# Two products of the quantised feed-forward loop move from POOL to DVE, and a tile's chain spans one round less

## The diff under test

POOL's loop over the tiles is removed; DVE does both products itself. It rounds tile n-1 (before: n-2) and masks tile n at the end of the same round. TensorE transposes tile n-2 and projects tile n-3, and ScalarE makes `magic` of tile n, after the copy of tile n-2, in round n.

```diff
--- before.py
+++ after.py
@@ -1430,18 +1430,6 @@
                     pool.wait_ge(x_rounded, k - 1)
                     q = blocks(xunit[:, k - 2, :])
                     nc.gpsimd.tensor_tensor(q, q, spread(xscale[:, k - 2, :]), ALU.mult).then_inc(xq_ready, 1)
-            for n in range(NT + 2):
-                if n < NT:
-                    pool.wait_ge(inv_ready, n + 1)
-                    nc.gpsimd.tensor_tensor(blocks(unit[:, n % LAG, :]), blocks(h[:, n % 2, :]), spread(inv[:, n % 2, :]),
-                                            ALU.mult).then_inc(unit_ready, 1)
-                if n >= 2:
-                    m = n - 2
-                    pool.wait_ge(rounded, m + 1)
-                    if m >= 2:
-                        pool.wait_ge(h_turned, m - 1)
-                    nc.gpsimd.tensor_tensor(blocks(hq[:, m % 2, :]), blocks(unit[:, m % LAG, :]), spread(scale[:, m % LAG, :]),
-                                            ALU.mult).then_inc(hq_ready, 1)
 
         @block.tensor
         def _(pe):
@@ -1479,13 +1467,13 @@
                 ins.then_inc(down, 1)
 
             turn_in(0)
-            for n in range(NT + 4):
+            for n in range(NT + 3):
                 if n < NT:
                     up(n)
-                if n >= 4:
-                    project(n - 4)
-                if 3 <= n < NT + 3:
-                    turn(n - 3)
+                if n >= 3:
+                    project(n - 3)
+                if 2 <= n < NT + 2:
+                    turn(n - 2)
                 if n % GROUP == 0 and n // GROUP + 1 < NG:
                     turn_in(n // GROUP + 1)
 
@@ -1504,24 +1492,23 @@
                     act.wait_ge(x_rounded, k - 1)
                 nc.scalar.activation(xmagic[:, k % 2, :], xexp[:, k % 2, :], ACT.Relu, bias=minus_round[:], scale=ROUND).then_inc(x_magic, 1)
             x_in(0)
-            for n in range(NT + 4):
+            for n in range(NT + 3):
                 if n < NT:
                     act.wait_ge(gated, n + 1)
                     if n >= 2:
                         act.wait_ge(made, n - 1)
                     nc.scalar.activation(act_g[:, n % 2, :], ps_g[:, n % 2, 0:I_], ACT.Silu).then_inc(silu_ready, 1)
-                if 1 <= n < NT + 1:
-                    m = n - 1
-                    act.wait_ge(masked, m + 1)
-                    if m >= 2:
-                        act.wait_ge(rounded, m - 1)
-                    nc.scalar.activation(magic[:, m % 2, :], exponent[:, m % 2, :], ACT.Relu, bias=minus_round[:], scale=ROUND).then_inc(magic_ready, 1)
-                if 3 <= n < NT + 3:
-                    m = n - 3
+                if 2 <= n < NT + 2:
+                    m = n - 2
                     act.wait_ge(h_turned, m + 1)
                     if m >= 2:
                         act.wait_ge(down, m - 1)
                     nc.scalar.activation(hqT[:, m % 2, :, :].rearrange("p c k -> p (c k)"), ps_t[:, 0:IP], ACT.Copy).then_inc(h_stored, 1)
+                if n < NT:
+                    act.wait_ge(masked, n + 1)
+                    if n >= 2:
+                        act.wait_ge(rounded, n - 1)
+                    nc.scalar.activation(magic[:, n % 2, :], exponent[:, n % 2, :], ACT.Relu, bias=minus_round[:], scale=ROUND).then_inc(magic_ready, 1)
                 if n % GROUP == 0 and n // GROUP + 1 < NG:
                     x_in(n // GROUP + 1)
 
@@ -1553,46 +1540,53 @@
                                                    ALU.subtract).then_inc(x_rounded, 1)
             dve.wait_ge(padded, 2)
 
-            for n in range(NT + 5):
-                now, before, rounding = n < NT, 1 <= n < NT + 1, 2 <= n < NT + 2
+            for n in range(NT + 4):
+                now, rounding = n < NT, 1 <= n < NT + 1
                 hn = h[:, n % 2, :]
-                m, r = n - 1, n - 2
+                r = n - 1
                 if now:
                     dve.wait_ge(silu_ready, n + 1)
-                    if n >= 2:
-                        dve.wait_ge(unit_ready, n - 1)
                     nc.vector.tensor_tensor(hn[:, 0:I_], act_g[:, n % 2, :], ps_u[:, n % 2, 0:I_], ALU.mult).then_inc(made, 1)
-                if before:
-                    dve.wait_ge(unit_ready, m + 1)
-                    if m >= 2:
-                        dve.wait_ge(magic_ready, m - 1)
-                    nc.vector.tensor_scalar(exponent[:, m % 2, :].bitcast(I32), unit[:, m % LAG, :].bitcast(I32), EXPONENT, None,
-                                            ALU.bitwise_and).then_inc(masked, 1)
+                if rounding:
+                    dve.wait_ge(magic_ready, r + 1)
+                    link.issue(nc.vector.scalar_tensor_tensor(unit[:, r % LAG, :], magic[:, r % 2, :], ROUND, unit[:, r % LAG, :], ALU.add, ALU.add))
+                at_sum = link.count
                 if now:
                     dve.wait_ge(made, n + 1)
                     link.issue(nc.vector.tensor_reduce(amax[:, n % 2, :], blocks(hn), AX, ALU.max, apply_absolute_value=True))
                 at_amax = link.count
                 if rounding:
-                    dve.wait_ge(magic_ready, r + 1)
-                    link.issue(nc.vector.scalar_tensor_tensor(unit[:, r % LAG, :], magic[:, r % 2, :], ROUND, unit[:, r % LAG, :], ALU.add, ALU.add))
+                    dve.wait_ge(chain, at_sum)
+                    nc.vector.scalar_tensor_tensor(unit[:, r % LAG, :], magic[:, r % 2, :], ROUND, unit[:, r % LAG, :], ALU.add,
+                                                   ALU.subtract).then_inc(rounded, 1)
                 if now:
+                    dve.wait_ge(chain, at_amax)
                     if n >= LAG:
                         dve.wait_ge(hq_ready, n - LAG + 1)
-                    dve.wait_ge(chain, at_amax)
                     link(nc.vector.tensor_scalar(scale[:, n % LAG, :], amax[:, n % 2, :], SIXTH, 1e-12, ALU.mult, ALU.max))
                     link.issue(nc.vector.reciprocal(inv[:, n % 2, :], scale[:, n % LAG, :]))
                 at_inverse = link.count
                 if rounding:
-                    link.settle()
-                    nc.vector.scalar_tensor_tensor(unit[:, r % LAG, :], magic[:, r % 2, :], ROUND, unit[:, r % LAG, :], ALU.add,
-                                                   ALU.subtract).then_inc(rounded, 1)
+                    dve.wait_ge(rounded, r + 1)
+                    if r >= 2:
+                        dve.wait_ge(h_turned, r - 1)
+                    nc.vector.tensor_tensor(blocks(hq[:, r % 2, :]), blocks(unit[:, r % LAG, :]), spread(scale[:, r % LAG, :]),
+                                            ALU.mult).then_inc(hq_ready, 1)
                 if now:
                     dve.wait_ge(chain, at_inverse)
                     nc.vector.tensor_scalar(inv[:, n % 2, :], inv[:, n % 2, :], MINUS, None, ALU.mult).then_inc(inv_ready, 1)
-                if n >= 5:
-                    m = n - 5
+                if n >= 4:
+                    m = n - 4
                     dve.wait_ge(down, m + 1)
                     nc.vector.tensor_tensor(g.x[:, m, :], ps_y[:, m % 2, 0:D], g.x[:, m, :], ALU.add).then_inc(added, 1)
+                if now:
+                    dve.wait_ge(inv_ready, n + 1)
+                    nc.vector.tensor_tensor(blocks(unit[:, n % LAG, :]), blocks(hn), spread(inv[:, n % 2, :]), ALU.mult).then_inc(unit_ready, 1)
+                    dve.wait_ge(unit_ready, n + 1)
+                    if n >= 2:
+                        dve.wait_ge(magic_ready, n - 1)
+                    nc.vector.tensor_scalar(exponent[:, n % 2, :].bitcast(I32), unit[:, n % LAG, :].bitcast(I32), EXPONENT, None,
+                                            ALU.bitwise_and).then_inc(masked, 1)
 
 
 DH_, HK_, HV_ = 4, 32, 64
```

## What the kernel has to compute

```python
def fp4_quant_dequant(x):                     # along the last dim, BLOCK = 16
    xb = x.reshape(shape[:-1] + (shape[-1] // BLOCK, BLOCK))
    scale = jnp.max(jnp.abs(xb), axis=-1, keepdims=True) / 6.0
    scale = jnp.maximum(scale, jnp.float32(1e-12))
    xn = xb / scale
    idx = jnp.searchsorted(_MID, jnp.abs(xn))
    q = _GRID[idx] * jnp.sign(xn) * scale
    return q.reshape(shape)

def fp4_linear(x, w):
    return jnp.einsum('bsk,nk->bsn', fp4_quant_dequant(x), fp4_quant_dequant(w))

gate = fp4_linear(x, w_gate)
y = fp4_linear(x, w_up)
h = silu(gate) * y
return fp4_linear(h, w_down)
...
x = x + _L1_ffn_ref(_layernorm(x, axis=-1), L1_ffn_w_gate, L1_ffn_w_up, L1_ffn_w_down)
x = x + _L1_attn_b_ref(...)
x = x + _L1_ffn_ref(_layernorm(x, axis=-1), L1_ffn_w_gate, L1_ffn_w_up, L1_ffn_w_down)
```

## The kernel as it stood

| what | value |
|---|---|
| median of 3 runs | 1460.89 us (1452.16 to 1462.39) |
| profiled execution | 1456.0 us, its span 1454.3 us |
| DVE busy, whole span | 797.1 us (55%) |
| PE busy, whole span | 1029.8 us (71%) |
| ACT busy, POOL busy, whole span | 505.0 us (35%), 490.8 us (34%) |
| first feed-forward loop, first gated product to last addition | 872.53 to 943.31 us of the span |
| second loop, the same | 1380.72 to 1451.48 us of the span |
| both loops' stretches (872.5 to 945, 1380.7 to 1454.3): DVE, PE, ACT, POOL busy | 114.4, 93.8, 49.2, 54.2 of 146.1 us |

### Profiler output for the unedited kernel

One profiled execution on the slowest core, in us unless ns is written; L12 is line 12 of the kernel. 1 busy time (PEld: TensorE's weight loads), 2 busy tenths in 40 slices (PEclk: granted clock), 3 DMA queues, 4 the chain that ended last, 5 costly groups with the idle time before them and its releaser, 6 DMA issues. The chain is left out here.

```text
span 1454.3 us, 19327 instructions
## 1 busy us (share of the span) xinstructions
PE 1029.8 (71%) x6125; PEld 790.0 (54%) x6125; DVE 797.1 (55%) x2093; ACT 505.0 (35%) x1205; POOL 490.8 (34%) x756
## 2 busy tenths in 40 slices
PE   3189999973947899886494726655257999894366
PEld 3057777762735677675273624423037888783244
DVE  6823232234447567554447578778723644426887
ACT  2145544421423766673142423237100111012232
POOL 2312222213633223221362033320455554603333
PEclk8679999985979999997696969868557999895697
DMA  2090000010110000000111000000032233110000
GB/s 65 27 281 2 1 1 2 1 30 22 48 44 1 1 1 1 1 1 30 41 47 42 1 1 1 0 1 0 23 87 64 64 96 95 50 34 0 1 8 22
DMA packets 80194, 45.01 MB, mean 31 GB/s; under 512 B 29984, under 2 KB 73248, under 8 KB 79968
## 3 DMA queue, kind: packets, MB, share of 16 engines
q1 hardware_dynamic: 77152, 37.75, 9.6%
q0 software_dynamic: 2944, 6.04, 1.7%
HBM read 31.27 MB, written 12.49 MB: 30 GB/s over the span
## 5 line engine op out<-in xcount | busy, mean ns | idle before, releaser
L823 POOL TENSOR_SCALAR_AFFINE_SELECT cha_pr<-cha_pr 128x256 f32<-128x256 f32 x128 | 52.5, 411 | 171.9 <-ACT cha_pr L971 171.9
L1213 POOL TENSOR_TENSOR at_qkT<-at_part 128x512 f32<-128x512 f32 x48 | 60.9, 1270 | 143.7 <-DVE at_part L1280 143.7
L1017 DVE RECIPROCAL cha_rden<-cha_ps_o 128x4 f32<-128x4 f32 x64 | 11.7, 183 | 157.6 <-PE cha_ps_o L888 157.6
L1308 DVE TENSOR_REDUCE at_negm<-at_ps_s 128x1 f32<-128x256 f32 (+1 forms) x144 | 45.9, 360 | 79.6 <-PE at_ps_s L1159 74.3
L1238 ACT ACTIVATE at_pr<-at_ps_s,at_negm 128x256 f32<-128x256 f32 (+1 forms) x144 | 60.1, 424 | 78.1 <-DVE at_negm L1308 58.4
L971 ACT ACTIVATE cha_pr<-cha_ps_s 128x384 f32<-128x384 f32 x128 | 62.3, 487 | 48.5 <-PE cha_ps_s L870 48.4
L2007 PEld LDWEIGHTS dlr_ps_x<-dlr_inverse,dlr_LTm 128*128 128x128 f32 x384 | 56.9, 229 | 30.3 <-DMA dlr_inverse<-inverse_planes 23.0
L2007 PE MATMUL dlr_ps_x<-dlr_inverse,dlr_LTm 128*128 128x128 f32 x384 | 59.2, 315 | 18.6 <-DMA dlr_inverse<-inverse_planes 18.6
L2179 DVE TENSOR_TENSOR dlr_inverse<-dlr_ps_m,dlr_inverse 128x512 f32<-128x512 f32 x32 | 22.0, 689 | 85.0 <-PE dlr_ps_m L2022 84.9
L1155 PE MATMUL at_ps_s<-at_qkT 128*128 128x256 f32 (+1 forms) x288 | 67.7, 345 | 0.0
L886 PE MATMUL cha_ps_o<-cha_V,cha_pr 128*128 128x128 f32 x256 | 63.5, 330 | 2.2 <-POOL cha_pr L823 2.2
(11 more groups left out here) (432 smaller groups left out, 2998.1 us busy)
## 6 DMA issues: line engine op xcount, KB each, us to landing
dlr_inverse<-inverse_planes SPq DMA_DIRECT2D x32, 256.0 KB, 4.1
dlr_spread<-decay_rows SPq DMA_DIRECT2D x16, 256.0 KB, 4.4
lt_planes<-all_xnT SPq DMA_DIRECT2D x16, 256.0 KB, 5.2
early_W<-in_L_ffn_W SPq DMA_DIRECT2D x1, 2048.0 KB, 11.2
early_b<-in_L_ffn_b SPq DMA_DIRECT2D x1, 2048.0 KB, 15.7
x_rows<-all_xn SPq DMA_DIRECT2D x8, 256.0 KB, 2.3
moe_xs<-y_rows SPq DMA_DIRECT2D x8, 256.0 KB, 3.7
inverse_planes<-all_zeros SPq DMA_DIRECT2D x1, 1032.0 KB, 11.3
```

The costliest lines, as they stand in the source:

```text
L823: nc.gpsimd.affine_select(out=diag, in_=diag, compare_op=ALU.is_ge, fill=0.0, base=0, pattern=[[0, 2], [1, P]], channel_multiplier=-1).the ...
L1213: nc.gpsimd.tensor_tensor(qkT[:, b % NBUF, 2 * c:2 * c + u, :].rearrange("p u t -> p (u t)"), part[:, i % 2, 0, 0:u * T], part[:, i % 2, 1 ...
L1308: ins = nc.vector.tensor_reduce(negm[:, k, j:j + 1], ps_s[:, i % 2, span(j)], AX, ALU.max, negate=True)
```

## Timing with the edit

Run time went up by 1.8%.

The changed kernel takes 1485.4 us (median of 4 runs, 1476.54 to 1491.59), the kernel before 1459.54 us in the same comparison: ratio 1.018, 95% interval 1.0115 to 1.0246, so it is slower, by 26 us between the medians. The profiled execution took 1476.54 us, the shortest of the four, with a span of 1474.8 us.

A forecast was written before the change was run, and what follows sets the result against it. VectorE was taken to set the pace, in a closed ring with ScalarE of about 4.95 us per round. Per stage 17.5 - 5.5 = +12 us, +24 for two, from 1460.9, less a little: 1483 us, range 1473 to 1491.

The forecast's parts named there:

- The products on DVE: Feed-forward rounds: both products moved to DVE, 0.48 us each, leave its own work at 3.98 us per round.
- The wait: DVE idle after each mask, for ScalarE's magic then silu: 1.0 us, round about 4.95 us; 0.5 us more in three rounds.
- The drain: Last gated product to last addition: loses a round and POOL's handovers, from 14.6 to about 9 us per stage.
- The sum: Both feed-forward stages: 17.5 - 5.5 = +12 us per stage, +24 us for the two.
- The way to the other side: Feed-forward loops: ScalarE's stretch after the mask hidden, rounds 3.98 us, only the drain shortens: 1450 us; no separate chance given.

## Looking back

### Why the prediction was right, and where its terms were off

**The main cause.** The change shortens each tile's chain by a round and has ScalarE make magic of tile n (the rounding constant) ahead of silu of tile n+1. That puts the two one after the other between DVE's last instruction of a round, the mask of the exponents, and its first one of the next, the gated product. DVE then stands idle for 1.03 us in nearly every round: in the first loop it waited 17.3 us for silu, where it had waited 2.6 us. The round went from 3.97 to 4.93 us. That this is the cause was tried from both sides: with the shorter chain alone, the products left on POOL, the kernel took 1493.93 us against 1455.06 us (1.0234, interval 1.0182 to 1.0286); with silu put ahead of magic in the changed kernel it took 1457.1 us against 1455.06 us (1.0024, interval 0.9995 to 1.0053). The first loop of the profiled executions gives the shares: 70.8 us before, 69.6 with only the products moved, 72.3 with the whole change but silu ahead of magic, 85.5 with the change. So of the 14.8 us that the loop grew by, 13.2 come from the order of these two instructions of ScalarE.

**The products on DVE.** It was predicted that two more products cost DVE as much per round as POOL's wait (0.33 us) and the mask's slow execution beside POOL (0.98 in place of 0.36 us) had, so that its own work would be 3.98 us per round. Right, within 0.1 us: it measured 3.89 us in the changed kernel, and with the products moved alone the kernel took 1453.44 us against 1455.06 us (0.9983, interval 0.9948 to 1.0017). The products were estimated at 0.48 us, from one of 1,024 elements; they measured 0.49 and 0.55 us in the records, of which part overlaps with the instruction behind.

**The wait.** DVE's idle time behind its mask was predicted as 0.52 us from magic to silu, 0.44 us of silu and 0.06 us of handing over, 1.0 us, and the round as about 4.95 us; measured were 1.03 and 4.93 us. In the three rounds in which ScalarE copies the quantised x of the next four tiles between magic and silu, the wait was 1.52 us, the 0.5 us more that were predicted. First to last gated product was put at about 73 us and measured 74.1 us. The Trainium skill ("PSUM — Partial Sum Buffer", "Engine vs sequencer instructions") states that the queues of ScalarE, VectorE and GpSimd are strictly first in, first out. By that rule a silu that is ready can't pass a magic that waits, and the traces agree: silu came 0.52 us behind the start of magic in the changed kernel's rounds without that copy, though its input had been there for over 3 us (TensorE's product ended at 936.60 us, silu started at 940.37 us), and with only its place in the program changed it ended 1.85 us ahead of its use.

**The drain was mis-sized.** The stretch from the last gated product to the start of the last addition was to shrink by 5.5 us, from 14.6 to about 9, as it loses a round and POOL's handovers. It measured 11.2 us, 3.4 us less than before (to the end of that addition, as in the table: 14.9 and 11.5 us). A round is 3.97 us, which leaves some 1.5 us of the 5.5 for the handovers, and that is the part that didn't come. With the shorter chain alone the stretch to the end of the addition was 11.2 us, 3.7 us less; with only the products moved it was 14.1 us, 0.8 us less; with both it was 11.5 us, so beside the shorter chain taking POOL out saved nothing. The end of the first loop in the kernel before, and then in the changed kernel:

```profile
937.29 0.84 POOL L1443 TENSOR_TENSOR ff_hq<-ff_unit,ff_scale 128x384 f32<-128x384 f32 x1 [1.08 <-DVE ff_unit L1587]
938.47 1.65 PE L1478 MATMUL ff_ps_y<-all_wdT,ff_hqT 128*128 128x128 f32 x6 [0.58 <-ACT ff_hqT L1524]
939.91 0.85 PE L1470 MATMUL ff_ps_t<-all_ident,ff_hq 128*128 128x128 f32 x3
943.02 0.29 DVE L1595 TENSOR_TENSOR all_x<-ff_ps_y,all_x 128x128 f32<-128x128 f32 x1 [2.58 <-PE ff_ps_y L1478]
```

```profile
951.53 0.56 DVE L1573 TENSOR_TENSOR ff_hq<-ff_unit,ff_scale 128x384 f32<-128x384 f32 x1
952.00 0.48 DVE L1581 TENSOR_TENSOR all_x<-ff_ps_y,all_x 128x128 f32<-128x128 f32 x2
952.43 1.62 PE L1466 MATMUL ff_ps_y<-all_wdT,ff_hqT 128*128 128x128 f32 x6 [1.22 <-DVE all_x L1581]
953.84 0.85 PE L1458 MATMUL ff_ps_t<-all_ident,ff_hq 128*128 128x128 f32 x3
956.96 0.29 DVE L1581 TENSOR_TENSOR all_x<-ff_ps_y,all_x 128x128 f32<-128x128 f32 x1 [2.58 <-PE ff_ps_y L1466]
```

The last product with the scales is there at 938.13 and 952.09 us, but TensorE's program has the down product of the tile before ahead of the transposes, so these start 1.78 and 1.75 us after their data. From the start of that down product the rest takes 4.8 us in both kernels: TensorE's down product, its transposes and its last down product end the drain, so a last product that is ready a little earlier changes nothing. With the shorter chain alone it was ready 0.84 us ahead of the transposes, and the rest took 4.8 us too. A down product takes 1.62 us here and 0.91 us in rounds at the full clock (at 934.18 us, where the granted clock was 1.00). From 945 to 957.25 us the granted clock was 0.57 on average, so TensorE spent most of the drain at the lower of its two levels, 1.2 GHz; the kernel before had 0.55 in its drain (933 to 943.3 us). What the drain would take at the other level, or with the transposes first, wasn't tried.

**The sum.** +12 us per loop was predicted and +14.8 us measured (85.54 - 70.78). Of the 2.8 us between them 2.1 are the drain's and 0.7 the rounds' (+18.2 us where the sum had +17.5; its own figures, 73 less 55.9, give 17.1). That the whole still came out as forecast (1483 us, measured 1485.4) has some luck in it. In the profiled executions the two loops cost 29.5 us more and the span grew by 20.5 us, since the stretch between the loops, whose code is the same, took 429.2 us in the changed kernel and 437.4 us before. In the three kernels of the experiments that stretch took 441.3, 441.0 and 439.0 us, so it varies by more than the small terms here. Whether the kernel or the single execution makes it vary isn't shown; the ten runs of the kernel with only the products moved lie up to 20.5 us apart.

**The way to the other side.** It was said that with the wait hidden the kernel would take 1450 us and that the program's order rules this out. The order does rule it out as the change has it. Turning the order round hid silu entirely, but the kernel then took 1457.1 us and not 1450. Its first loop took 72.3 us, where that forecast has 65.3 (70.8 less 5.5). Of the 7.0 us 4.6 lie in the rounds, where DVE still waited 0.25 us for magic each time (4.14 us, not 3.98), and 2.4 in the drain, which was 11.8 us to the end of the last addition and not 9.4.

### What to carry to other kernels

When a chain over several engines is made one round shorter, walk once around the round: after the leading engine's last instruction, what must other engines do before its first instruction of the next round? Each of those stretches is idle time for it in every round, and was free while a round of slack lay between. Here the change brought 3.4 us once per loop, in the drain, and cost about 1 us of idle time in each of 15 rounds; the order of two instructions on the engine that is not the bottleneck decided it.

### What the runs showed of the hardware

- An instruction of DVE on 24 elements per partition can be held up by POOL (GpSimd). The scaling of the inverses (`TENSOR_SCALAR`, 128x24) takes 0.17 us with POOL idle. In the kernel with the shorter chain and the products on POOL it took 0.49 us where it started at 931.53 us during POOL's product (931.15 to 931.99), and ended at 932.02 us. The reciprocal of the same size, issued 0.34 us earlier and inside the same product of POOL, took its usual 0.30 us.
- The mask of 384 elements takes 0.36 us alone and 0.98 us when it starts 0.08 us after the start of a product of POOL: it ends 0.22 us after that product. The first of the two rounding additions (`SCALAR_TENSOR_TENSOR`) takes 0.54 us alone and 1.21 us when it starts 0.03 us after the start of POOL's product, and ends 0.40 us after that product. Both in the kernel before:

```profile
921.27 0.84 POOL L1443 TENSOR_TENSOR ff_hq<-ff_unit,ff_scale 128x384 f32<-128x384 f32 x1
921.35 0.98 DVE L1569 TENSOR_SCALAR ff_exponent<-ff_unit 128x384 int32<-128x384 int32 x1 [0.33 <-POOL ff_unit L1436]
...
935.37 0.84 POOL L1443 TENSOR_TENSOR ff_hq<-ff_unit,ff_scale 128x384 f32<-128x384 f32 x1 [1.35 <-DVE ff_unit L1587]
935.40 1.21 DVE L1577 SCALAR_TENSOR_TENSOR ff_unit<-ff_magic,ff_unit 128x384 f32<-128x384 f32 x1
```

- Each of the three (0.17, 0.36 and 0.54 us alone) ends its own duration less 0.14 us after POOL's product, which is what waiting for POOL's whole instruction would give, and not a shared rate. The Trainium skill ("SBUF — State Buffer", "SBUF: two separate sides") states that DVE and GpSimd share one pair of ports as an "exclusive lock", not a split of the bandwidth. On DVE's side, by that section, instructions in a two-port mode take part in it, and those with two inputs in SBUF when GpSimd's instruction reads SBUF. These traces agree for the mask, the small scaling and the rounding addition; POOL's own products took 0.84 us in each case, so nothing here shows POOL waiting.
